# Gated linear attention with a local-attention FFN: the head outputs' norm and gate shared out anew between GpSimd, ScalarE and VectorE

### What does this kernel compute?

```python
o = _delta_rule(q, k, v, alpha, beta, D_param)        # 16 heads of 64, 8 x 512 tokens
g = (x @ Wg).reshape(Bb, Tt, H, DH)
on = o * jax.lax.rsqrt(jnp.mean(o * o, -1, keepdims=True) + EPS) * onorm_w
o = g * jax.nn.silu(on)
return o.reshape(Bb, Tt, H * DH) @ Wo
...
x = x + s * g      # s: attention branch, g: SiLU of the FFN branch
```

### What was edited?

Before, GpSimd computed the reciprocal root of the mean squares by a power, multiplied the outputs by it and then by the norm weights, ScalarE took SiLU of the whole, and GpSimd multiplied by the gate. Now GpSimd multiplies by the norm weights as soon as the squares are taken. ScalarE computes the reciprocal root as exp(-0.5 ln(ms)) and applies it as the per-partition scale of SiLU, in sixteen instructions of 64 columns instead of one of 1024. GpSimd's gate product waits until the subtraction after the substitution (`b32_rdy`) has been done. The two 32-row copies into `T64` move from VectorE to ScalarE, and a table set for exp and ln is loaded explicitly in two places.

```diff
         def gate_heads(i, s):                                    # GpSimd
             o3 = flat(on).rearrange("p c (h d) -> p (c h) d", d=DH)
-            pool.wait_ge(ms_rdy, 1 + i + 1)
-            tt(ro[:, :], ms[:, :], mhalf[:, :], ALU.pow).then_inc(ro_rdy, 1)
-            pool.wait_ge(ro_rdy, 1 + i + 1)
-            tt(o3, o3, heads(ro[:, :], NQ), ALU.mult).then_inc(on_mid, 1)
-            pool.wait_ge(on_mid, 1 + i + 1)
+            pool.wait_ge(osq_rdy, 1 + i + 1)
             tt(o3, o3, onw[:, :].rearrange("p (o d) -> p o d", o=1).to_broadcast([P, NQ, DH]), ALU.mult).then_inc(on_rdy, 1)
 
-        def gate_heads_end(i, s):
-            pool.wait_ge(sl_rdy, 1 + i + 1)
+        def gate_heads_end(i, s, mid):
+            if mid:
+                pool.wait_ge(b32_rdy, 1 + 2 * mid[0] + 1)
+            pool.wait_ge(sl_rdy, 1 + i * NQ + NQ)
             pool.wait_ge(g_rdy, 1 + val(i, 2, 2))
...
+        def out_norms(i, s):                                     # ScalarE
+            act.wait_ge(ms_rdy, 1 + i + 1)
+            A(lro[:, :], ms[:, :], ACT.Ln).then_inc(lro_rdy, 1)
+            act.wait_ge(lro_rdy, 1 + i + 1)
+            A(ro[:, :], lro[:, :], ACT.Exp, scale=-0.5).then_inc(ro_rdy, 1)
+
         def out_heads(i, s):
             act.wait_ge(on_rdy, 1 + i + 1)
-            A(flat(on), flat(on), ACT.Silu).then_inc(sl_rdy, 1)
+            act.wait_ge(ro_rdy, 1 + i + 1)
+            for c in range(NT):
+                for h in range(GH):
+                    r = c * GH + h
+                    A(on[:, c, h * DH:(h + 1) * DH], on[:, c, h * DH:(h + 1) * DH], ACT.Silu, scale=ro[:, r:r + 1]).then_inc(sl_rdy, 1)
...
+        def spread32(i):
+            act.wait_ge(b32_rdy, 1 + 2 * i + 1)
+            act.wait_ge(y64_ps, 1 + i)
+            for r in range(2):
+                q = slice(32 * r, 32 * r + 32)
+                A(T64[q, :, q], T32[q, :, :], ACT.Copy).then_inc(t64_rdy, 1)
...
                 first_tap(i, s, 1)
+            if now:
+                out_norms(now[0], now[1])
+            if conv:
                 silu(i, 0)
             if gated is not None:
+                nc.scalar.preload_act_table_set("natural_log_exp_and_others")
                 gates(gated)
...
                 first_tap(i, s, 3)
+            if mid:
+                spread32(mid[0])
+            if conv:
                 silu(i, 2)
...
                 silu(i, 5)
+                nc.scalar.preload_act_table_set("natural_log_exp_and_others")
                 decay_exp(i, s, bt, 0)
...
-        def merge32(i):                                          # VectorE
-            dve.wait_ge(y64_ps, 1 + i)
-            for r in range(2):
-                q = slice(32 * r, 32 * r + 32)
-                V.tensor_copy(T64[q, :, q], T32[q, :, :]).then_inc(t64_rdy, 1)
...
-            if mid:
-                merge32(mid[0])
```

More of the change, by code:

```diff
@@ L908, in delta_phase @@
     ro = sb("ro", [P, NQ])
+    lro = sb("lro", [P, NQ])
     on = sb("on", [P, NT, GW])
@@ L1008, in delta_phase @@
     ro_rdy = sem("ro_rdy")
-    on_mid = sem("on_mid")
+    lro_rdy = sem("lro_rdy")
     on_rdy = sem("on_rdy")
@@ L1240, in merge32 @@
             else:
-                pool.wait_ge(on_mid, 1 + i)
                 pool.wait_ge(on_rdy, 1 + i)
@@ L1278, in turn @@
                 gate_heads(now[0], now[1])
-                gate_heads_end(now[0], now[1])
+                gate_heads_end(now[0], now[1], mid)
             if mid:
```

### What did one profiled run look like?

The page is one execution under the profiler, slowest core; times in us unless marked ns, Lnnn a source line. Parts: engine busy times, 40 slices in busy tenths (PEclk is TensorE's granted clock), DMA queues, the critical chain, the costliest instruction groups (busy, mean ns, idle before and its releaser), DMA issues.

```text
span 4102.8 us, 89187 instructions
## 1 busy us (share of the span) xinstructions
PE 3643.1 (89%) x31322; PEld 2397.4 (58%) x31322; DVE 2905.7 (71%) x6282; ACT 1883.1 (46%) x3999; POOL 1602.9 (39%) x1443
## 2 busy tenths in 40 slices
PE   5999999999999999857889889888888898898886
PEld 3555555555555555435666666666666566666565
DVE  3666666666666666558887887888888878878761
ACT  2444444444444444435544554555545545555441
POOL 2111111111111111025665666565656565656542
PEclk9999999999999999969899999999999999999986
DMA  2000000000000000021111111211111111111110
GB/s 111 1 16 0 16 0 16 0 16 0 16 0 16 0 16 0 10 74 31 32 29 21 47 29 30 46 28 39 35 20 48 30 30 44 27 41 34 21 41 6
DMA packets 298988, 104.01 MB, mean 25 GB/s; under 512 B 273264, under 2 KB 286832, under 8 KB 297840
## 3 DMA queue, kind: packets, MB, share of 16 engines
q1 hardware_dynamic: 298624, 99.33, 9.9%
HBM read 73.87 MB, written 25.95 MB: 24 GB/s over the span
## 4 chain that ended last, share of the span: by engine, by line
PE 28%; DVE 15%; issue 6%; ACT 4%; POOL 2%; DMA 1%; SPq 1%; DVEq 0%; POOLq 0%; ACTq 0%
DVE d_acc L1547 5%; PE d_ps L1957 3%; PE d_ps L2077 3%; PE d_ps L2062 3%; PE d_ps L1883 3%; PE d_ps L2096 3%; PE d_ps L1919 2%; PE d_ps L1936 2%; PE d_ps L1928 1%; DVE d_AT L1596 1%; POOL d_qk L1184 1%; DVE d_pw L1650 1%; DVE d_m L1558 1%; PE d_ps L1898 1%; PE d_ps L2072 1%
## 5 line engine op out<-in xcount | busy, mean ns | idle before, releaser
L242 POOL TENSOR_TENSOR f_qk<-f_m 128x512 f32<-128x512 f32 x128 | 163.1, 1274 | 1289.9 <-DVE f_m L431 1289.9
L1547 DVE SCALAR_TENSOR_TENSOR d_acc<-d_ps,d_cw,d_acc 128x511 f32<-128x511 f32 (+2 forms) x594 | 437.3, 743 | 52.1 <-ACT d_acc L1317 38.0
L1883 PE MATMUL d_ps<-d_xnT,d_wqkv 128*128 128x512 f32 x792 | 421.9, 660 | 9.8 <-DVE d_acc L1547 9.8
L330 ACT ACTIVATE f_pr<-f_sm,f_nb,f_qsc 128x256 f32<-128x256 f32 (+1 forms) x512 | 289.1, 566 | 160.9 <-DVE f_nb L468 159.0
L731 PE MATMUL f_ps<-f_m,f_w 128*128 128x512 f32 (+1 forms) x704 | 308.5, 594 | 14.5 <-DVE f_m L512 14.5
L1184 POOL TENSOR_TENSOR d_qk<-d_m 128x512 f32<-128x512 f32 x130 | 164.8, 1268 | 283.4 <-DVE d_m L1558 275.5
L462 DVE CUSTOM_DVE_ANT_0 f_sm<-f_ps,f_mask 128x256 f32<-128x256 f32 (+1 forms) x512 | 179.8, 387 | 134.5 <-PE f_ps L638 128.7
L1189 POOL TENSOR_TENSOR d_rn<-d_ss,d_mhalf 128x8 f32<-128x8 f32 x129 | 222.7, 1727 | 133.1 <-DVE d_ss L1568 130.7
L1352 ACT ACTIVATE d_m<-d_qk 128x512 f32<-128x512 f32 x130 | 81.7, 628 | 393.2 <-POOL d_qk L1184 393.2
L1317 ACT ACTIVATE d_acc<-d_ps,d_cw 128x512 f32<-128x512 f32 x198 | 153.0, 774 | 226.0 <-PE d_ps L1883 224.3
L663 PE MATMUL f_ps<-f_v,f_pT 128*128 128x64 f32 x1792 | 237.0, 273 | 19.3 <-DVE f_pT L476 19.3
(11 more groups left out here) (212 smaller groups left out, 8898.7 us busy)
## 6 DMA issues: line engine op xcount, KB each, us to landing
d_wqkv<-in_dwqkv SPq DMA_DIRECT2D x33, 768.0 KB, 4.2
blocks_scratch<-d_LT SPq DMA_DIRECT2D x128, 64.0 KB, 2.0
d_T<-inverse_scratch SPq DMA_DIRECT2D x128, 64.0 KB, 2.2
f_xin<-in_x SPq DMA_DIRECT2D x9, 512.0 KB, 4.4
d_xnT<-xnT_scratch SPq DMA_DIRECT2D x9, 512.0 KB, 5.0
xnT_scratch<-f_xT SPq DMA_DIRECT2D x8, 512.0 KB, 3.4
gate_scratch<-f_gate SPq DMA_DIRECT2D x8, 512.0 KB, 2.7
d_xnG<-xnT_scratch SPq DMA_DIRECT2D x8, 512.0 KB, 3.3
```

The source lines that it names most:

```text
L330: nc.scalar.activation(pr[:, u % AHEAD, j, k0:], sm[:, u % AHEAD, j, k0:], ACT.Exp, bias=nb[:, u % AHEAD, j:j + 1], scale=qsc[:, 0, w, h:h ...
L1547: V.scalar_tensor_tensor(out=a[:, k:], in0=ps[:, CV_BANK[n], 0:T - k], scalar=cw[:, X, s * CT + t, TAPS - 1 - k:TAPS - k], in1=a[:, k:], o ...
L1883: last = mm(ps[:, CV_BANK[n], :], wqkv[:, X, k, t * P:(t + 1) * P], xnT[:, k, :], start=k == 0, stop=k == KC - 1)
```

### How long did it take before?

| what | value |
|---|---|
| time, median of 3 (range) | 4118.98 us (4107.46 to 4120.94) |
| profiled execution: time, span | 4104.66 us, 4102.8 us |
| busy: PE, DVE | 3643.1 us (89%), 2905.7 us (71%) |
| busy: ACT, POOL | 1883.1 us (46%), 1602.9 us (39%) |
| chain that ended last: PE, DVE, issue, ACT, POOL | 28%, 15%, 6%, 4%, 2% |

### What was expected?

VectorE was taken to bound plain turns, with TensorE waits in the others; 1.6 us in 16 plain turns (26 us) and perhaps 0.5 us in others gave about 30 us: 4088 us, 8 times in 10 between 4052 and 4116.

### What happened to the run time?

New time over old: 0.9929, so faster.

The changed kernel takes 4084.14 us (median of 4 runs, 4081.85 to 4095.27), against 4119.81 us before (4107.46 to 4120.94): ratio 0.9929, 95% interval 0.9906 to 0.9952. In 13 later runs beside the experiments the kernel before had a median of 4113.22 us, in another 13 one of 4113.5 us, so the gain is about 29 us by the ratio. The profiled executions are 4104.66 and 4081.85 us.

A forecast was written before the change was run, and what follows sets the result against it.

The forecast's parts named there:

- VectorE's steps end with GpSimd's products: Plain turn's substitution: VectorE's first step (1.74 us) and 64-element product (704 ns) stall behind GpSimd, worth 2 to 3.5 us.
- The new stall: Plain turn's tail: the weight product beside the mean squares' reduction stalls their small scaling about 1 us, delaying TensorE's merge.
- The sum in plain turns: 16 plain turns: net about 1.1 us at the subtraction plus half the copies' time, 1.6 us each, 26 us.
- the two copies: 32-row copies leaving VectorE: 2 x 529 ns, half counted because TensorE's chain soon takes over.
- The other turns: Turns other than plain: perhaps 0.5 us each, for an unstalled gate step and one table load less.
- the forecast's rival: Sixteen SiLU deliver the third convolution's first tap late, half a microsecond a turn: 4135 us; slower by over 0.3%: 0.11.
- The rival's price: Sixteen SiLU of 64 columns at 348 ns each hold ScalarE 5.6 us instead of 1.06.

### Why the prediction came out right, and what it had not seen

The main cause of the measured gain, as far as the runs show it, is VectorE's shorter tail in the plain turns, half of all, which no longer waits for GpSimd's products beside the substitution. With the same idle work put into TensorE's waits in both kernels, and the clock near full, the first plain turn of a cycle of four (its third turn) fell from 64.9 to 62.8 us, and the second (its fourth) from 64.3 to 62.8 us. With more idle work, so that the clock holds almost throughout, the kernel before took 4091.85 us and the changed one 4069.03 us: 22.8 us less, with some 15 us of falls left in the one and some 13 us that the idle work itself costs the other (estimates from their turns). The change itself measured about 29 us (ratio 0.9929, 0.9906 to 0.9952). How much of the engines' gain shows in an execution is set by TensorE's granted clock, which the forecast did not contain: in the two executions traced, which are 22.8 us apart, the third turns gained 18.7 us together and the fourth turns 0.2 us.

**VectorE's steps end with GpSimd's products: right.** The forecast read from one turn that a four-element step ended with GpSimd's weight product, and that 64-element products averaging 704 ns had met another. With GpSimd's products elsewhere they took 162 and 226 ns, and a GpSimd product put back beside them lengthened a 16-element product to GpSimd's own 1.89 us. The Trainium skill says the same in "SBUF — State Buffer", section "SBUF: two separate sides": VectorE and GpSimd share a pair of ports, and whichever instruction starts first holds it to its end when the VectorE one has two SBUF inputs or uses both ports. The traces agree as to who waits: the reduction to the mean squares, with one input, took 1.22 us with a GpSimd product beside it and without. The ports themselves no run shows.

**The new stall: right in size.** About 1 us was forecast for the scaling of the mean squares, which now meets the weight product. It rose from 174 to 1151 ns and moved the tail's chain back by 0.8 us. Without it, with the weight product made to wait for the scaled mean squares, plain turns were as short as 61.3 us, but the kernel took 4085.01 us all the same, while turns with gates grew to 76.8 us at a granted share of 0.82.

**The sum in plain turns: near, by other terms.** Forecast were 1.6 us a plain turn: 1.1 at the subtraction (2.1 that TensorE's merge leaves, less the new stall) and half of the two copies' 1.06 us. In the changed kernel's third turns the subtraction starts 2.2 us earlier. The 2.1 was too small: it was read from a turn in which the merge was interrupted for 0.72 us and ended 12.8 us into the tail. In another third turn of the kernel before, whose tail starts at 3456.74 us, it ended at 11.9 us and the subtraction started at 14.9 us all the same:

```profile
3467.84 0.75 PE L1984 MATMUL d_ps<-d_Y,d_R 32*32 32x32 f32 x64
```

So 3.1 us were to be had; the new stall moved the merge's end back by 0.8 us, to 12.6, and 2.2 were left. The copies, half of which was counted, brought little here: VectorE's first step of the next tile comes 2.4 us earlier, 0.2 more than the subtraction. The 1.0 us of the copies came back as a wait that the forecast did not have: GpSimd's product for the next tile, now behind the postponed gate product, runs beside a 512-element step of VectorE, which takes 1.56 us instead of 0.69. In the executions traced a third turn gained 2.7 us on average, part of it by the clock, and a fourth nothing: there the convolution ran at the lower clock and held the subtraction, and the 0.8 us that were left went again in the tiles behind the tail. That is 1.35 us a plain turn, near 1.6 by luck as much as by the sum.

**The other turns: wrong.** Half a microsecond was forecast for each, from an unstalled gate step and a table load less. (Sixteen of these and the 26 us of the plain turns make 34 us; the forecast wrote about 30.) The turns with gates gained nothing: 69.1 us at full clock in both kernels with the idle work. The output turns lost 0.5 us at full clock, 73.9 to 74.4 us, because there ScalarE takes up the sixteen SiLU late: VectorE waited 0.91 us for the third convolution's first tap, which it had not done before, and a 512-element step took 1.52 us in place of 1.02. That was the forecast's rival, seen in a quarter of the turns and not in the plain ones.

**The rival's price: too high.** Sixteen SiLU were put at 5.6 us from a row of 348 ns. One takes 335 ns, but the sixteen together took 3.92 us, since each starts before the last has ended. The Trainium skill has it in "ScalarE: Activation LUTs", section "What ACT_TABLE_LOAD costs": consecutive activations overlap by about 93 ns. The trace agrees: (3.92 - 0.335) / 15 = 239 ns from start to start, 96 ns less than one takes.

**What was missing: the clock.** The forecast took TensorE's times as fixed. In the kernel before, the same four matmuls took 1.98 or 3.78 us, and the same plain turn of the same kernel 64.9 us at a granted share of 0.97 or 67.9 us at 0.90. Put together from turns with little or no loss, some of them from the kernels with idle work, four turns cost 73.9 + 69.1 + 65.0 + 64.5 = 272.5 us before and 74.4 + 69.1 + 62.8 + 62.8 = 269.1 us after: 3.4 us less, eight times over about 27 us, an estimate. The clock adds to that 4.0 us in the cycles before in which it falls in the third turn (276.5 us), 0.7 us in the others (273.2 us), and 3.9 us in the changed kernel (273.0 us). So against cycles with that fall the losses cancel and the 3.4 us of the engines show; against the others they don't. The profiled execution of before has both kinds, and an early turn at 0.84 that cost 73.7 us against 68.8 after; it took 4104.66 us, less than the median of its kernel. The other executions lost more to the clock: over 26 later runs the mean granted share lies between 0.938 and 0.950, the slowest run (4132.83 us) having the lowest and the fastest (4104.15 us) the highest, while the traced one has 0.949. Where in them it fell is not known, as they were not traced. Nor is it settled how the 29 us divide: at the same mean share of 0.950 one run of each kernel took 4104.15 and 4095.27 us, 9 us apart, while the changed kernel without its new stall kept the whole gain at 0.945 (4085.01 us).

How much the clock matters, three runs show. Idle work on TensorE in the plain turns alone took the kernel before from 4113 to 4087.72 us. The very same idle work took the changed kernel to 4112.92 us, by falls in the tiles and in the turns with gates. Delaying the gate product alone in the kernel before gave 4117.8 us: its subtraction came 1.3 to 2.0 us earlier, the next tile's first step 1.0 us at most, and turns with gates grew to 77.0 us at 0.82. So 4088 us was near 4084 us for a reason that holds, and by luck as well: a sum of equal merit for each of those kernels would have been off by as much as the whole gain. What stays open is a rule by which to tell from a timeline in which turn the clock will fall, and what the two copies are worth, which were not moved alone.

### What carries over to other kernels?

Where TensorE waits a few times in every loop, look at the granted clock turn by turn before and after, and compare turns at the same clock: here only those told what a shift between other engines was worth. To price such a shift, fill TensorE's waits with idle products in both kernels and compare these; then see whether the idle work itself lengthens a turn. To keep the gain, it can pay to leave the fill in, as 4069.03 us against 4084.14 us shows here, and it can cost, as the smaller fill's 4112.92 us shows. The small step of VectorE that ended at the same moment as a GpSimd product had waited for it (1.74 us against 0.16). Moving the product frees such a step, but see which steps the product, and the GpSimd work pushed back behind it, meet in their new place.

### What did the runs show of the hardware that was not expected?

- Idle matmuls made a kernel faster by 26 us (4113.22 to 4087.72 us), and the same ones made its changed form slower by 29 us (4084.14 to 4112.92 us). The Trainium skill describes the pattern in "TensorE: Matmul & The Clock Gate", section "HAM oscillation — how this bites in real kernels": a kernel whose TensorE waits for a transfer in every pass of its loop drops to the lower clock and starts every pass cold. The traces agree in part: here the waits are for VectorE and ScalarE, and the fall comes in some turns and not in others (third turns of 67.9 and of 64.9 us in one execution).
- A stall of VectorE and a fall of the clock went together. In the fourth turns of the changed kernel the scaling takes 1.17 us, TensorE's wait for the masked block product is 3.33 us, where the fourth turns before have 2.42, and the convolution behind it runs at the lower clock; the subtraction then waits 1.73 us for TensorE. With the stall taken away, the fourth turns behind the first cycle ran at 0.95 to 0.97 instead of 0.92. That the stall causes the fall is not shown: the third turns have a wait as long (3.35 us), and there the same convolution took 1.98 us. Timeline of that place in a fourth turn of the changed kernel:

```profile
2967.17 1.08 PE L1999 MATMUL d_ps<-d_Y,d_R 32*32 32x32 f32 x64 [3.33 <-DVE d_Y L1692]
2968.18 2.94 PE L1898 MATMUL d_ps<-d_xnT,d_wqkv 128*128 128x512 f32 x4
...
2971.85 0.69 DVE L1697 TENSOR_TENSOR d_kbg<-d_T,d_ps 128x512 f32<-128x512 f32 x1 [1.73 <-PE d_ps L1999]
```

- GpSimd's product of a 128x1024 tile with itself took 1.89 us and that with the 128x16 reciprocal roots spread over it 1.90 us; that with a second 128x1024 tile, the gate, took 2.35 us.
